# Forty instead of 32 batch-on-partition units per full tile in a DLRM interaction kernel, with some sums on VectorE

## The diff under test

The groups 2 and 0 each get one more cross twin, so that a block has 10 cross units instead of 8, and there are 80 twin columns instead of 88 (84 instead of 92 columns with the four lone ones). The sums of every fourth cross unit of a tile go to VectorE as two reductions of 512 elements. The sums of the first two cross pairs no longer fit into the z bank of their own; they lie in `z_shared`, at rows of the third bank that the reductions leave free, and TensorE adds them into `z_ps` by one matmul with the identity per block. Columns of the low twins come in another order: twin 3 against all high twins first, then the rest. The weights are loaded in pieces of eight slots, each after one more turn, instead of five growing pieces. The turns of the first tile run ahead from the eleventh on instead of the sixth, and the tower's parameters are loaded later.

```diff
-CROSS = {2: [15, 14], 1: [13, 12, 11], 0: [7, 6, 5]}
+CROSS = {2: [15, 14, 13], 1: [13, 12, 11], 0: [7, 6, 5, 4]}
...
     low = range(GROUP - 1, -1, -1)
-    across = [("twin", a, m) for m in range(TWINS - 1, GROUP - 1, -1) for a in low if keep(a, m)]
+    high = range(TWINS - 1, GROUP - 1, -1)
+
+    across = [("twin", a, m) for a in low[:1] for m in high if keep(a, m)]
+    across += [("twin", a, m) for m in high for a in low[1:] if keep(a, m)]
     out += across[:8] + [("lone", 0, None)] + across[8:]
...
+SHARED = 2
...
-W_CUTS = [0, 6, 22, 44, 74, W_SLOTS]
+
+W_CUTS = [0] + list(range(6, W_SLOTS - 4, 8)) + [W_SLOTS]
...
+def cross_at(s, g, n):
+
+
+    at = 2 * CROSSES.index((s, g)) + n
+    return 32 * at + 20 if at < 2 * SHARED else (at - 2 * SHARED) * 2 * GROUP
...
+def by_vector(n):
+
+    t = max(t for t in range(TILES) if CROSS0[t] <= n)
+    return t in VECTOR_SUMS and (n - CROSS0[t]) % VECTOR_SUMS[t] == VECTOR_SUMS[t] - 1
...
+VECTOR_SUMS = {t: 4 for t in range(TILES)}
...
-AHEAD, AHEAD_FROM = 2, 6
+AHEAD, AHEAD_FROM = 2, 11
...
-            while cross and place(*cross[0]) + SUM_LAG <= place(t, u):
-                out.append(("S", *cross.pop(0)))
+            for c in list(cross):
+                if place(*c) + (1 if by_vector(nth(*c)) else SUM_LAG) <= place(t, u):
+                    out.append(("S", *c))
+                    cross.remove(c)
...
 def add_quad(out, t, q):
+    if q == QUADS - 2:
+        out.append(("G", t, 0))
     out.append(("R", t, q))
...
-            sp.wait_ge(s_turn, turn_count(0, 1))
-            load_weights(1)
-            sp.wait_ge(s_turn, turn_count(0, 4))
-            for g in range(2, len(W_CUTS) - 1):
+            for g in range(1, len(W_CUTS) - 1):
+                sp.wait_ge(s_turn, turn_count(0, g + 1))
                 load_weights(g)
-            sp.dma_start(ids_sb[:, first:, :], ids[:, first:, :]).then_inc(s_ids[1], 16)
+                if g == 4:
+                    sp.dma_start(ids_sb[:, first:, :], ids[:, first:, :]).then_inc(s_ids[1], 16)
...
-                if (kind, t, n) == ("T", 0, (8,)):
+                if (kind, t, n) == ("Z", 0, 1):
                     load_parameters()
...
+            def sum_cross(t, u):
+                _, s, g, blk = UNITS[t][u]
+                dve.wait_ge(s_prod, UNIT0[t] + u + 1)
...
+                for half in range(2):
+                    part = prod_x[:, nth(t, u) % CROSS_RING, half * GROUP_COLS:(half + 1) * GROUP_COLS]
+                    last = dve.tensor_reduce(z_cross(t, blk, s, g, half), part.rearrange("p (n c) -> p n c", c=EMBED),
+                                             AX.X, ALU.add)
+                last.then_inc(s_sum[1], 1)
...
+            def add_shared(t):
+                all_summed(t, CROSSES[:SHARED])
+                for blk in range(TILE_BLOCKS[t]):
+                    last = pe.matmul(z_ps[:, blk * P:(blk + 1) * P], lhsT=z_shared[:, blk, :], rhs=ident[:, :],
+                                     start=False, stop=False)
+                last.then_inc(s_shared, 1)
```

More of the change, by code:

```diff
@@ L183, in z_row @@
     return bank * P + 32 * group + 2 * quad + half
+def cross_at(s, g, n):
+    at = 2 * CROSSES.index((s, g)) + n
+    return 32 * at + 20 if at < 2 * SHARED else (at - 2 * SHARED) * 2 * GROUP
 def cross_row(s, g, n, field):
-    return CROSS_BANK * P + CROSSES.index((s, g)) * PER_CROSS + n * 2 * GROUP + field
+    bank = CROSS_BANK - 1 if CROSSES.index((s, g)) < SHARED else CROSS_BANK
+    return bank * P + cross_at(s, g, n) + field
 def dense_row(d):
     return (CROSS_BANK - 1) * P + 32 * (d // 4) + 28 + d % 4
+def by_vector(n):
+    t = max(t for t in range(TILES) if CROSS0[t] <= n)
+    return t in VECTOR_SUMS and (n - CROSS0[t]) % VECTOR_SUMS[t] == VECTOR_SUMS[t] - 1
+VECTOR_SUMS = {t: 4 for t in range(TILES)}
 GROUP_RING, PROJ_RING, PROD_RING, CROSS_RING = 3, 3, 8, 3
@@ L196, with turn_groups @@
 LEAD, SHORT_LEAD = 5, 3
-AHEAD, AHEAD_FROM = 2, 6
+AHEAD, AHEAD_FROM = 2, 11
 TOWER_FROM = 2
+def turn_groups(t):
+    by = 2 * PACK[t]
+    if t == 1:
+        return ([((k, k + 1), False) for k in range(0, GROUP, 2)] +
+                [((k, k + 1), True) for k in range(GROUP, TWINS, 2)])
+    if PACK[t] > 1:
+        return ([(tuple(range(k, k + by)), False) for k in range(0, TWINS // 2, by)] +
+                [((k, k + 1), True) for k in range(TWINS // 2, TWINS, 2)])
+    return [(tuple(range(k, k + by)), False) for k in range(0, TWINS, by)]
 def schedule():
@@ L212, in schedule @@
     ends = [(t, unit_of_pack(t, n)) for t, n in visits]
-    anywhere = [(1, u) for u in range(len(UNITS[1]))]
     turns = {}
@@ L216, in schedule @@
         limit = ends[-1]
[L217 to L222, removed]
+        for ks, late in reversed(turn_groups(t)):
+            first = min(u for u, x in enumerate(UNITS[t]) if turned_for(t, x) > ks[0])
+            spots, lead = ([(t, u) for u in range(len(UNITS[t]))], SHORT_LEAD) if late else (ends, LEAD)
             spot = max(s for s in spots if place(*s) <= place(t, first) - lead and s < limit and s not in turns)
             for m in (TWINS - 1 - k for k in ks):
-                assert place(*spot) >= last_use(t - 1, m), (t, k, spot, last_use(t - 1, m), UNIT0[t])
+                assert place(*spot) >= last_use(t - 1, m), (t, ks, spot, last_use(t - 1, m), UNIT0[t])
             turns[spot] = ("T", t, ks)
@@ L316, in tower_kernel @@
         z_x = sb("z_x", [P, 2, BLOCKS, P])
+        z_shared = sb("z_shared", [P, BLOCKS, P])
         sel = sb("sel", [P, 2 * 32])
@@ L345, in tower_kernel @@
         s_red = sem("reduced")
-        s_sum = sem("cross_summed")
+        s_sum = [sem("cross_summed_by_scalar"), sem("cross_summed_by_vector")]
+        s_zero = sem("z_shared_cleared")
+        s_shared = sem("shared_sums_added")
         s_flip = sem("cross_sums_turned")
@@ L397, in group_slot, with summed, z_cross @@
             return (t * GROUPS + GROUPS - 1 - g) % GROUP_RING
+        def summed(n):
+            mine = by_vector(n)
+            return s_sum[mine], sum(by_vector(x) == mine for x in range(n + 1))
+        def z_cross(t, blk, s, g, n):
+            at = slice(cross_at(s, g, n), cross_at(s, g, n) + 2 * GROUP)
+            return z_shared[:, blk, at] if CROSSES.index((s, g)) < SHARED else z_x[:, t % 2, blk, at]
         def group_turn(t, k):
@@ L501, in sum_cross @@
                 act.wait_ge(s_prod, UNIT0[t] + u + 1)
[L503 to L508, removed]
+                if CROSSES.index((s, g)) < SHARED:
+                    wait(act, s_shared, t)
+                    if t == 0:
+                        act.wait_ge(s_zero, 1)
+                else:
+                    wait(act, s_flip, t - 1)
+                for half in range(2):
+                    for f in range(2 * GROUP):
+                        p = half * 2 * GROUP + f
+                        x = prod_x[:, n % CROSS_RING, p * EMBED:(p + 1) * EMBED]
+                        last = act.activation(x, x, ACT.Copy, accum_out=z_cross(t, blk, s, g, half)[:, f:f + 1])
+                last.then_inc(s_sum[0], 1)
             def flip(t):
@@ L541, in _ @@
             for kind, t, n in EVENTS:
-                if (kind, t, n) == ("T", 0, (8,)):
+                if (kind, t, n) == ("Z", 0, 1):
                     load_parameters()
-                elif kind == "L":
+                if kind == "L":
                     copy_lone(t, n)
-                elif kind == "S":
+                elif kind == "S" and not by_vector(nth(t, n)):
                     sum_cross(t, n)
@@ L559, in _ @@
             dve.memset(sel[:, :], 0.0).then_inc(s_sel, 1)
+            dve.memset(z_shared[:, :, :], 0.0).then_inc(s_zero, 1)
             dve.wait_ge(s_sel, 1)
@@ L564, in turned @@
             def turned(t, ks):
+                if t:
+                    dve.wait_ge(s_prod, max(last_use(t - 1, TWINS - 1 - k) for k in ks) + 1)
                 dve.wait_ge(s_turn, turn_count(t, ks[0]))
@@ L613, in multiply_cross @@
                 dve.wait_ge(s_proj, U + 1)
-                wait(dve, s_sum, n - CROSS_RING + 1)
+                if n >= CROSS_RING:
+                    dve.wait_ge(*summed(n - CROSS_RING))
                 target = rows[:, group_slot(t, g), blk:blk + 1, :].to_broadcast([P, 2, GROUP_COLS])
@@ L617, in multiply_cross @@
                                   proj[RING.index(("U", t, u)) % PROJ_RING][:, :, :], target, ALU.mult).then_inc(s_prod, 1)
+            def sum_cross(t, u):
+                _, s, g, blk = UNITS[t][u]
+                dve.wait_ge(s_prod, UNIT0[t] + u + 1)
+                if CROSSES.index((s, g)) < SHARED:
+                    wait(dve, s_shared, t)
+                    dve.wait_ge(s_zero, 1)
+                else:
+                    wait(dve, s_flip, t - 1)
+                for half in range(2):
+                    part = prod_x[:, nth(t, u) % CROSS_RING, half * GROUP_COLS:(half + 1) * GROUP_COLS]
```

(15 more changed lines are left out.)

## The computation

```python
e = jnp.stack([tbl_0[ids[:, 0]], ..., tbl_31[ids[:, 31]]], axis=1)   # 2048 x 32 x 64
pw = jnp.einsum('bpi,pij->bpj', e[:, ids_x, :], w)                   # 496 pairs, 64 x 64 each
z = jnp.einsum('bpj,bpj->bp', pw, e[:, ids_y, :])
h = jnp.concatenate([z, dense_ctx], axis=1)
h = jnp.maximum(h @ W_top1 + b_top1, 0.0)
h = jnp.maximum(h @ W_top2 + b_top2, 0.0)
y = h @ W_top3
```

## Where the time went without the edit

| | |
|---|---|
| median of 3 runs | 827.09 us (827.02 to 827.16) |
| the profiled execution's own time | 827.11 us |
| its span in the profile | 825.3 us |
| TensorE matmul busy | 784.6 us (95%) |
| VectorE busy | 619.4 us (75%) |
| ScalarE busy | 573.9 us (70%) |
| GpSimd busy | 484.0 us (59%) |
| TensorE idle in front of turns, waiting for gathered rows, first 130 us | 31.4 us |

### Profiler output for the unedited kernel

One profiled execution on the slowest core, in us unless ns is written; L12 is line 12 of the kernel. 1 busy time (PEld: TensorE's weight loads), 2 busy tenths in 40 slices (PEclk: granted clock), 3 DMA queues, 4 the chain that ended last, 5 costly groups with the idle time before them and its releaser, 6 DMA issues.

```text
span 825.3 us, 16504 instructions
## 1 busy us (share of the span) xinstructions
PE 784.6 (95%) x4864; PEld 329.3 (40%) x4864; DVE 619.4 (75%) x602; ACT 573.9 (70%) x4242; POOL 484.0 (59%) x518
## 2 busy tenths in 40 slices
PE   0579999999999999999999999999999999999998
PEld 0245564444444333333333333333333344434344
DVE  0358888878788888777679888777768898776771
ACT  0017995688778786977687786977667788766751
POOL 6777777777777777777773577774640377200000
PEclk9999999999999999999999999999999999999999
DMA  3561111111111111111110011110100011000000
GB/s 105 212 241 29 27 29 26 29 27 29 28 28 28 27 28 27 28 27 28 29 28 14 18 29 27 29 27 17 25 17 1 14 27 28 13 1 3 1 2 0
DMA packets 18543, 27.96 MB, mean 34 GB/s; under 512 B 9024, under 2 KB 9208, under 8 KB 17816
## 3 DMA queue, kind: packets, MB, share of 16 engines
q0 software_dynamic: 16384, 16.81, 10.4%
q1 hardware_dynamic: 1352, 8.53, 2.7%
q10 hardware_dynamic: 720, 1.58, 0.6%
HBM read 26.87 MB, written 0.01 MB: 33 GB/s over the span
## 4 chain that ended last, share of the span: by engine, by line
PE 71%; POOL 18%; issue 7%; DVE 2%; DMA 1%; DVEq 0%; ACT 0%; POOLq 0%
PE proj L690 30%; POOL rows L431 18%; PE z_ps L719 16%; PE proj L707 11%; PE desk_ps L732 5%; PE proj L669 3%; PE desk_ps L753 2%; PE proj L694 2%; PE proj L732 1%; DMA rows<-tbl,ids_sb 1%; DVE prod_x L616 1%; PE proj L753 1%; DVE prod L587 0%; DVE prod L593 0%; PE desk_ps L727 0%
## 5 line engine op out<-in xcount | busy, mean ns | idle before, releaser
L431 POOL DMA_INDIRECT rows<-tbl,ids_sb x512 | 483.3, 944 | 224.5 <-issue 153.8
L507 ACT ACTIVATE prod_x<-prod_x 128x64 f32<-128x64 f32 x2048 | 490.0, 242 | 63.3 <-DVE prod_x L616 62.7
L603 DVE TENSOR_TENSOR prod<-proj,vT 128x768 f32<-128x768 f32 (+2 forms) x356 | 371.0, 1078 | 82.2 <-PE proj L690 81.1
L507 ACT ACTIVATION_READ_ACCUMULATOR prod_x<-prod_x 128x1 f32 x2048 | 385.4, 188 | 0.0
L690 PE MATMUL proj<-vT,w_sb 64*128 64x384 f32 (+2 forms) x1760 | 369.6, 531 | 2.6 <-DVE vT L570 1.1
L690 PEld LDWEIGHTS proj<-vT,w_sb 64*128 64x128 f32 x1760 | 157.0, 189 | 194.2 <-issue 75.9
L616 DVE TENSOR_TENSOR prod_x<-proj,rows 128x1024 f32<-128x1024 f32 x128 | 155.8, 1217 | 39.2 <-PE proj L707 37.1
L719 PE MATMUL z_ps<-prod,sel 128*32 128x384 f32 (+2 forms) x1840 | 179.5, 513 | 0.0
L707 PE MATMUL proj<-w_sb,vT 64*128 64x512 f32 x512 | 137.1, 612 | 1.3 <-DVE prod L587 0.6
L494 ACT ACTIVATE v_lone<-vT 64x384 f32<-64x384 f32 (+2 forms) x80 | 43.4, 543 | 77.5 <-DVE vT L570 76.6
L719 PEld LDWEIGHTS z_ps<-prod,sel 128*32 128x32 f32 x1840 | 49.3, 109 | 115.0 <-issue 81.8
(11 more groups left out here) (34 smaller groups left out, 122.3 us busy)
## 6 DMA issues: line engine op xcount, KB each, us to landing
rows<-tbl,ids_sb POOLq DMA_INDIRECT x512, 2.4
w_sb<-w_cols SPq DMA_DIRECT2D x1, 2944.0 KB, 18.5
w_sb<-w_cols SPq DMA_DIRECT2D x1, 1920.0 KB, 11.4
w_sb<-w_cols SPq DMA_DIRECT2D x1, 1408.0 KB, 6.4
w_sb<-w_cols SPq DMA_DIRECT2D x1, 1024.0 KB, 5.0
w_sb<-w ACTq DMA_DIRECT2D x1, 1024.0 KB
w_sb<-w ACTq DMA_DIRECT2D x1, 512.0 KB
w_sb<-w_cols SPq DMA_DIRECT2D x1, 384.0 KB, 3.2
```

Of the source, the lines that this page charges most:

```text
L431: pool.indirect_dma_start(rows[:, turn % GROUP_RING, blk, at:at + EMBED], None, tables[field], bass.IndirectOffsetOnAxis(ap=ids_sb[:, FIRS ...
L507: last = act.activation(x, x, ACT.Copy, accum_out=z_x[:, t % 2, blk, at + p:at + p + 1])
L603: last = dve.tensor_tensor(into[:, :, at], slot[:, :, at], target, ALU.mult)
```

## Timing with the edit

Run time went up by 0.77%.

The changed kernel takes 833.47 us (median of 4 runs, 833.09 to 833.80) against 827.07 us for the kernel before: ratio 1.0077, 95% interval 1.0065 to 1.0089. It is slower by 6.4 us. The profiled execution took 833.09 us, with a span of 831.3 us.

A forecast was written before the change was run, and what follows sets the result against it. TensorE, busy 784.6 of 825.3 us, was taken to bound the kernel. Saving 7.6 us behind the gather wait gave 819.5 us at best; 2 us for gathered rows and 2 us for VectorE made 823.5 us, range 818.5 to 829.5 us.

The forecast's parts named there:

- about 94%: VectorE in the third tile: its predicted busy share of the shortened stretch once the new sums are added.
- TensorE will wait; I take 2 us: Stretches where no tower work gives VectorE air: TensorE waits for VectorE, 2 us added to the kernel.
- The saving on TensorE: Cross units replacing twin columns save TensorE 0.69 us per block, 7.6 us over the 11 blocks behind the gather wait.
- the 3.9 us that I took: TensorE's matmuls adding the shared sums: 128 columns streamed per block at 0.244 us, 3.9 us in all.
- A wait for gathered rows: Third tile: column 18 instead of 22 first needs the next pair of twins, whose gathers land later; 2 us added.
- The floor that I had put at 283.8 us: Third tile's first cross unit waits for the 224th gather, landing at 283.8 us, so earlier savings turn into a wait.
- The strongest way to end slower: VectorE limits TensorE in visits without tower work, 0.4 us in some 25, 10 us, giving 831 us; slower had chance 0.21.

## Looking back

### Why the prediction was wrong

The forecast was 823.5 us, faster, with a range of 818.5 to 829.5 us. The kernel took 833.5 us, slower by 6.4 us than the 827.1 us of before.

**The main cause is VectorE's time for its new sums.** I had priced the sums right, at 1.2 us per unit (1.27 us in the trace). Of VectorE's time in the third tile I expected about 94%, though my own terms give 93%; the trace shows 45.4 of 50 us, 91%. I then charged the kernel 2 us for the waits that follow. With VectorE's sums reading one number of each 64, and nothing else touched, the kernel took 822.8 us, 10.7 us less. With all sums moved to ScalarE and nothing left out it took 827.7 us, although VectorE then waited 5.6 us for ScalarE in the first tile, and with one in eight instead of one in four on VectorE 826.4 us. Behind VectorE's first copy of turned rows for the third tile the sums cost 6.8 us (564.7 against 557.9 us with ScalarE summing). The rest of their cost lies in the first two tiles: with the short sums the third tile began 3.8 us earlier. So the failed step is the term "TensorE will wait; I take 2 us", which measured 6.8 us. A share of 91% over a tile looked like room. But where VectorE's products follow one another, with no room between them, VectorE starts one every 1.13 us and TensorE could start a unit after 0.86 us. Around 503 us the trace shows TensorE's weight loads released by VectorE's products, which I read as the three shared buffers being full, and whatever VectorE does besides is TensorE's time as well. Over the whole kernel the short sums took 37.6 us off VectorE's busy time (662.3 to 624.7 us) and 10.7 us off the kernel's, a little over a quarter.

**The saving on TensorE was real, but half as large at the end.** I counted 0.69 us per block of 128 examples, 7.6 us for the 11 blocks behind the third tile's start. With the sums off VectorE that part fell from 561.7 to 557.9 us, 3.8 us. The first of its tiles saved 2.5 us of the 2.8 us that I had counted, the next 1.2 of 2.8, the last 1.1 of 2.1, and 1.0 us was given back in the tail, where the matmuls that add the shared sums (0.94 us there, 4.9 us in all instead of the 3.9 us that I took) stand between the last product and the tower. The steady part therefore holds a saving of 3.8 us and a cost of 6.8 us, which makes the 3.0 us that the changed kernel loses there.

**A wait for gathered rows did not come.** I took 2 us for the third tile, where an earlier column would need its rows sooner. In the changed kernel no engine waits for gathered rows behind 130 us, so this term measured nothing. Taken together: behind the third tile's first copy I had 3.6 us saved and the kernel lost 3.0. Of these 6.6 us, 4.8 are the sums and 3.8 the missing half of the saving, less the 2 us of this wait; the start adds 3.0 us.

**The start was taken for harmless.** I argued that what the first two tiles save would be lost in a wait for gathered rows in the third, and let nothing be lost there. But the first tile got 6.1 us longer, and the third began 3.0 us later. The change runs ahead with turns (TensorE's transposes of gathered rows) only from the eleventh on, so TensorE waits for VectorE's copy right after a turn, 2.1 and 3.3 us, and for some 7 us from the second stop on its granted clock is 0.50. I had the line of the diff before me and gave it no term. With that constant put back alone the first tile lost 7.9 us of length and the kernel took 831.3 us, 2.2 us less. Of the other 5.7 us, 3.6 went into a wait for gathered rows in the second tile, where this kernel stood 3.1 us at 140.8 us and the kernel before 0.3 us, and most of the rest into the low clock that came with it. So a floor set by the gathers is shown, at a place where I had not put it. The floor that I had put at 283.8 us in the third tile was just missed: with the short sums the first cross product of that tile began at 284.5 us, 0.7 us later than that, and without a wait.

**The strongest way to end slower had the right mechanism, but its 831 us came near by luck.** I named VectorE holding TensorE back in each visit without tower work (a visit is the point, every four packs of units, at which TensorE sums the finished columns), priced it at 10 us, and gave slower 21%. Its own terms give 831.5 us. Measured were 6.8 us for the sums there, not 10, with half of the saving gone and 3.0 us lost at the start, for which it had no term. The trace before showed enough to weigh it more: VectorE's products stood 1.13 us apart in it too.

What stays open: whether the weight pieces, the later parameters or the new order of the low twins bring something (with all three undone besides the turns the kernel took 832.3 instead of 831.3 us, within the spread of the runs), and why the fourth tile saved only 1.2 us. That VectorE's pace of 1.13 us, the same before and after, swallowed that part of the saving too is likely, but no run shows it.

### What to carry to other kernels

When work moves to an engine, compare how often that engine and the one ahead of it can start a unit, within the stretches in which neither has a pause; the busy share of a whole tile hides it. How much more buffers between the two would help was not tried here. If the consumer is already the slower of the two there, part of all that is added to it is added to the time, here over a quarter (10.7 of 37.6 us) at a busy share of 85% to 91%. And a constant in the diff that moves a producer's step right in front of its user deserves a term of its own: a round trip through a busy second engine cost 2.1 to 3.3 us each time here. And an engine that takes work over must have room in every stretch: ScalarE kept up with all sums in the fourth tile, but cost VectorE 5.6 us of waits in the first.

### What the runs showed of the hardware

A stop of 3.3 us went with a fall of TensorE's granted clock from 1.00 to 0.50 (2.4 to 1.2 GHz): TensorE was idle from 69.9 to 73.2 us, and the clock stood at 0.50 from about 72 to 79 us. A stop of 3.1 us before 143.9 us did the same in the kernel with the turns put back, at 0.50 from about 143 to 149 us. Shorter stops at 70 us went either way: with the short sums one of 2.3 us was followed by 0.83 on average from 70 to 80 us, with one sum in eight on VectorE one of 2.1 us left it at 1.00. The Trainium skill, in "TensorE: Matmul & The Clock Gate" under "Why this matters for your kernels", advises against idle gaps of TensorE between bursts of matmuls, because the clock is halved after them; the trace agrees for the two longer stops.

The profile of the kernel before shows a granted clock of 1.00 throughout, but its matmuls say otherwise before 49 us. Behind a stop of 5.2 us sixteen of them took 3.55 us, and 2.00 us a little later:

```profile
45.23 3.55 PE L690 MATMUL proj<-vT,w_sb 64*128 64x256 f32 x16
49.90 0.41 PE L669 MATMUL proj<-ident,rows 128*128 128x128 f32 x2 [1.11 <-DMA rows<-tbl,ids_sb]
50.24 2.00 PE L690 MATMUL proj<-vT,w_sb 64*128 64x256 f32 x16
```

So the clock row of these pages is to be checked against the length of equal matmuls. The changed kernel shows 1.00 from 40 to 50 us and the one with all sums on ScalarE 0.51, and sixteen matmuls took 3.79 and 3.74 us there: the same pace.

A matmul group that is paced by VectorE is still drawn as busy: TensorE showed 99.94 of 100 us from 450 to 550 us in the changed kernel and with ScalarE summing, though the second got through its fourth tile 1.6 us sooner. The waits stood in the weight loads' lines instead ("0.81 <-DVE prod L661").

VectorE's reduction of 512 numbers to 8 took 0.67 us, and a pair 1.27 us, as long as a product of 1024 (1.22 us). The Trainium skill, in "VectorE: DVE Perf Modes" under "Rules for kernel authors", tells one to expect no fast mode from tensor_reduce and to consider restructuring where it is on a hot path. The trace agrees: the pair of sums is no faster per number than the product.
